# Graph convolutions as dense products with an adjacency table formed once, in a network of graph and feed-forward layers on one core

**Trace summary.** How to read it: one execution, slowest core, us unless ns; L and a number is a source line. 1 busy time by engine, 2 the same in 40 slices (tenths; PEclk the granted TensorE clock), 3 DMA queues, 4 the chain that set the end, 5 groups by cost and what they waited for, 6 DMA issues and landing times. The chain is left out here.

```text
span 6223.7 us, 82293 instructions
## 1 busy us (share of the span) xinstructions
PE 3503.8 (56%) x18807; PEld 2923.0 (47%) x18808; DVE 2734.1 (44%) x8170; ACT 933.1 (15%) x2389; POOL 2552.4 (41%) x2784
## 2 busy tenths in 40 slices
PE   0266656656666624675655557555655299355373
PEld 0255545545545514553542236455555288355362
DVE  4455555555555571222535661444444311444213
ACT  0122222222222201111001112100000133000020
POOL 1255356445536502455106641266466100565202
PEclk9877878877777767776556668766677599666696
DMA  3222222222222205211002227433333298333484
GB/s 93 80 81 82 62 86 83 63 82 82 77 70 83 83 19 167 52 49 23 1 0 81 85 75 255 151 89 91 83 91 89 64 317 292 89 90 84 128 258 145
DMA packets 415643, 618.71 MB, mean 99 GB/s; under 512 B 127843, under 2 KB 308744, under 8 KB 415048
## 3 DMA queue, kind: packets, MB, share of 16 engines
q0 software_dynamic: 127008, 318.58, 18.6%
q1 hardware_dynamic: 276450, 297.45, 15.1%
q10 hardware_dynamic: 12096, 1.73, 0.2%
HBM read 539.85 MB, written 83.07 MB: 100 GB/s over the span
## 5 line engine op out<-in xcount | busy, mean ns | idle before, releaser
L615 POOL DMA_INDIRECT gine_got<-gine_table,src x1056 | 999.7, 947 | 994.5 <-ACT gine_msg L724 425.2
L711 PE MATMUL gine_p_sum<-gine_hot,gine_msg 128*128 128x128 f32 x4224 | 899.2, 350 | 599.6 <-DVE gine_hot L741 349.5
L711 PEld LDWEIGHTS gine_p_sum<-gine_hot,gine_msg 128*128 128x128 f32 x4224 | 762.0, 254 | 738.1 <-ACT gine_msg L724 562.9
L615 POOL DMA_INDIRECT gcn_got<-gcn_table,src x792 | 749.4, 946 | 509.0 <-issue 189.0
L1409 PE MATMUL gcn_p_sum<-gcn_hot,gcn_got 128*128 128x128 f32 x3168 | 659.0, 382 | 508.5 <-issue 216.4
L1409 PEld LDWEIGHTS gcn_p_sum<-gcn_hot,gcn_got 128*128 128x128 f32 x3168 | 592.7, 283 | 574.8 <-issue 315.2
L745 DVE TENSOR_TENSOR gine_got<-gine_got,gine_p_edge 128x256 f32<-128x256 f32 x1056 | 440.1, 417 | 658.7 <-remote 433.6
L724 ACT ACTIVATE gine_msg<-gine_got 128x256 f32<-128x256 f32 x1056 | 439.9, 417 | 1277.6 <-DVE gine_got L745 944.0
L1427 DVE TENSOR_TENSOR gcn_acc<-gcn_acc,gcn_p_sum 128x256 f32 x792 | 332.8, 420 | 553.4 <-PE gcn_p_sum L1409 219.4
L752 DVE TENSOR_TENSOR stack_acc<-stack_acc,gine_p_sum 128x256 f32 x1056 | 438.8, 415 | 2.7 <-DVE stack_acc L752 0.5
L615 POOL DMA_INDIRECT attend_got<-h_table,hrow x264 | 257.9, 977 | 391.0 <-SPq L51 247.5
(11 more groups left out here) (373 smaller groups left out, 4053.7 us busy)
## 6 DMA issues: line engine op xcount, KB each, us to landing
ffn_w<-in_L_ffn_W SPq DMA_DIRECT2D x76, 1024.0 KB
ffn_w<-in_L_ffn_w SPq DMA_DIRECT2D x60, 1024.0 KB, 6.5
ffn_w<-in_L_ffn_w SPq DMA_DIRECT2D x92, 512.0 KB
gine_got<-gine_table,src POOLq DMA_INDIRECT x1056
h_table<-score_rows SPq DMA_DIRECT2D x15, 1024.0 KB
ffn_b<-in_L_ffn_b SPq DMA_DIRECT2D x114, 128.0 KB, 7.7
gcn_got<-gcn_table,src POOLq DMA_INDIRECT x792
gine_table<-ln_rows SPq DMA_DIRECT2D x8, 768.0 KB, 3.9
```

What stands on the lines that cost most here:

```text
L615: pool.indirect_dma_start(got[:, u, :], None, table, bass.IndirectOffsetOnAxis(ap=rows[:, c:c + 1], axis=0)).then_inc(gathered[u], 16)
L711: ins = nc.tensor.matmul(p_sum[u % 4][:, half * P:(half + 1) * P], msg[:, u % U, half * P:(half + 1) * P], hot[:, u % U, :], start=True, s ...
```

**Timings so far.**

| What | Value |
|---|---|
| Median of three runs | 6229.28 us |
| The profiled execution's own time | 6225.2 us |
| Its span | 6223.7 us |
| Instructions | 82,293 |
| TensorE products, busy | 3503.8 us (56%) |
| VectorE, busy | 2734.1 us (44%) |
| GpSimd, busy | 2552.4 us (41%) |
| ScalarE, busy | 933.1 us (15%) |
| Mean granted TensorE clock | 0.743 of full speed |
| DMA | 618.71 MB, mean 99 GB/s |

**Task.**

```python
src = jnp.concatenate([edge_index[0], jnp.arange(n)])
dst = jnp.concatenate([edge_index[1], jnp.arange(n)])
ew = jnp.concatenate([edge_weight, jnp.ones((n,), edge_weight.dtype)])
deg = jax.ops.segment_sum(ew, dst, num_segments=n)
dinv = jnp.where(deg > 0, jax.lax.rsqrt(deg), 0.0)
norm = dinv[src] * ew * dinv[dst]
h = x @ W
msg = norm[:, None] * h[src]
return jax.ops.segment_sum(msg, dst, num_segments=n) + b
```

**Patch.** The weighted adjacency, a 1920 x 1920 table of float32 in HBM, is formed once, and each graph convolution becomes a dense product with it. Three parts are new.

`pair_edges` runs after the sort: it compares the edges of a chunk with each other (a transpose of their keys and an equality), and one small bf16 product for each chunk sums the weights of equal (source, target) pairs and tells which edge comes first. In the same stage SyncE writes zeros over two tables.

`Adjacency.send` issues one accumulating scatter for each chunk by GpSimd, alternately into the two tables, with at most one for each table in flight. The 264 scatters are spread over stages in front of the graph convolutions: 12 in each of the four MLPs of the first layer, 28 in the ranking of tokens, 3 for each block of the first feed-forward layer, 16 in the relation scores, 10 in the run search, 62 in the peaks, 46 in the edge weights, and 2 for each block of the switch layer, until none is left.

`gcn_conv` takes the place of `scale_rows`, `gcn_edges` and `gcn_linear`: it scales, multiplies by W first, and then reads both tables in 45 pieces of 128 x 640, adds them by VectorE and multiplies them, five float32 products of 256 columns for each piece.

Besides, the loop of GpSimd in `expert_blocks` is written out instead of looped, the tile of a chunk is computed on all 128 partitions instead of one, and `attrs_t` is released after the relational attention.

```diff
+class Adjacency:
...
+    def blank(self, eng, g):
+        run = 480
+        wide = NP * NP // P // run
+        for table in self.tables:
+            eng.dma_start(table[0:NP * NP, :].rearrange("(p k f) o -> p k (f o)", p=P, f=run),
+                          g.zero_row[:, 0:run].unsqueeze(1).to_broadcast([P, wide, run])).then_inc(self.blanked, 16)
+    def send(self, pool, count):
+        for c in range(self.next, min(self.next + count, EC)):
+            n, earlier = c % 2, c // 2
+            if c == 0:
+                pool.wait_ge(self.blanked, 32)
+            if earlier:
+                pool.wait_ge(self.sent[n], 16 * earlier)
+            pool.indirect_dma_start(self.tables[n], bass.IndirectOffsetOnAxis(ap=self.place[:, c:c + 1], axis=0),
+                                    self.value[:, c:c + 1], None, compute_op=ALU.add).then_inc(self.sent[n], 16)
+        self.next = min(self.next + count, EC)
...
+def pair_edges(nc, g):
...
+        @block.sync
+        def _(sp):
+            adj.blank(sp, g)
...
+        @block.tensor
+        def _(pe):
+            pe.wait_ge(keyed, 1)
+            for b in range(B + 2):
+                if b < B:
...
+                    for k in range(G):
+                        c = b * G + k
+                        ins = nc.tensor.transpose(p_key[b % 4][:, k, :], key[:, c:c + 1].to_broadcast([P, P]), g.ident[:, :])
+                    ins.then_inc(spread, 1)
+                if b >= 2:
+                    pe.wait_ge(compared, b - 1)
+                    for k in range(G):
+                        c = (b - 2) * G + k
+                        ins = nc.tensor.matmul(p_sum[c // EK][:, c % EK, :], same[:, (b - 2) % 4, k, :], parts[:, c, :], start=True, stop=True)
+                    ins.then_inc(summed, 1)
+        @block.vector
+        def _(v):
...
+            for b in range(B):
+                v.wait_ge(spread, b + 1)
...
+                nc.vector.tensor_tensor(same[:, b % 4, :, :], p_key[b % 4][:, :, :],
+                                        key[:, b * G:(b + 1) * G].unsqueeze(2).to_broadcast([P, G, P]), ALU.is_equal).then_inc(compared, 1)
...
+            nc.vector.tensor_tensor(adj.value[:, :], total[:, :], code[:, :], ALU.mult)
...
+            nc.vector.tensor_scalar(adj.place[:, :], spot[:, :], dump[:, 0:1], None, ALU.add)
...
-def scale_rows(nc, g, x, y, acc, table, relu=False):
...
-def gcn_edges(nc, g, table, acc):
...
-def gcn_linear(nc, g, agg, w, b, z):
...
+def gcn_conv(nc, g, x, w, b, z, relu=False):
+    adj = g.adj
+    J, S = 3, T // 3
+    steps = [(j, t) for j in range(J) for t in range(T)]
+    RA = 8
...
+        @block.sync
+        def _(sp):
...
+            adj.arrived(sp)
+            for n, (j, t) in enumerate(steps):
+                if n >= RA:
+                    sp.wait_ge(used, n - RA + 1)
+                for view, to in zip(views, (a, a2)):
+                    sp.dma_start(to[:, n % RA, :], view[t, :, j * S * P:(j + 1) * S * P]).then_inc(a_in[n % RA], 16)
+        @block.tensor
+        def _(pe):
+            def turn(t):
...
+                for k in range(2):
+                    ins = nc.tensor.transpose(p_t[:, 0, k, :], y[:, t, k * P:(k + 1) * P], g.ident[:, :])
+                ins.then_inc(turned, 1)
+            def linear(t):
...
+                for k in range(2):
+                    ins = nc.tensor.matmul(p_h[t % 2][:, 0:D], yt[:, t, k, :], w_sb[:, k, :], start=(k == 0), stop=(k == 1))
+                ins.then_inc(lin_done, 1)
+            pe.wait_ge(loaded, 32)
+            turn(0)
+            linear(0)
+            turn(1)
+            for n, (j, t) in enumerate(steps):
+                if j == 0 and t + 1 < T:
+                    linear(t + 1)
+                if j == 0 and t + 2 < T:
+                    turn(t + 2)
+                pe.wait_ge(h_ready, t + 1)
+                pe.wait_ge(a_ready, n + 1)
+                for d in range(S):
+                    if j and t == 0:
+                        pe.wait_ge(taken, (j - 1) * S + d + 1)
+                    ins = nc.tensor.matmul(p_out[d][:, 0:D], a[:, n % RA, d * P:(d + 1) * P], h[:, t, :], start=(t == 0), stop=(t == T - 1))
...
+                ins.then_inc(used, 1)
...
+        @block.vector
+        def _(v):
...
+            for n, (j, t) in enumerate(steps):
+                v.wait_ge(a_in[n % RA], 32 * (n // RA + 1))
+                nc.vector.tensor_tensor(a[:, n % RA, :], a[:, n % RA, :], a2[:, n % RA, :], ALU.add).then_inc(a_ready, 1)
+                if j and t == 3:
+                    finish(j - 1)
+            finish(J - 1)
...
-            with pool.Fori(0, nb // 2) as i:
-                for u in range(2):
-                    pool.wait_ge(y_ready, i * 2 + (u + 3))
...
+            for n in range(nb):
+                u = n % 2
+                g.adj.send(pool, edges)
+                pool.wait_ge(y_ready, n + 3)
...
```

More of the change, by code:

```diff
@@ L153, in place_edges @@
     lane = ph.sb("lane", [EP, EJ])
-    chunk0 = ph.sb("chunk0", [1, EC])
-    passed, tile_of, first = ph.sb("passed", [1, EC, T]), ph.sb("tile_of", [1, EC]), ph.sb("first", [1, EC])
+    chunk0 = ph.sb("chunk0", [P, EC])
+    passed, first = ph.sb("passed", [P, EC, T]), ph.sb("first", [1, EC])
     drop, drop_sum = ph.sb("drop", [EP, EJ]), ph.sb("drop_sum", [EP, 1])
@@ L455, in _, with __init__, arrived @@
             store(act, nc.scalar.copy, 0, range(len(batches)))
+class Adjacency:
+    def __init__(self, nc, g, sb):
+        self.nc = nc
+        self.tables = [g.dram(f"adjacency{n}", [NP * NP + P, 1]) for n in range(2)]
+        self.place, self.value = sb("place", [P, EC], I32), sb("value", [P, EC])
+        self.blanked = nc.alloc_semaphore("adjacency_blanked")
+        self.sent = [nc.alloc_semaphore(f"adjacency_sent{n}") for n in range(2)]
+        self.next = 0
+    def blank(self, eng, g):
[14 more added lines that the diff above has]
+        self.next = min(self.next + count, EC)
+    def arrived(self, eng):
+        assert self.next == EC
+        for n in range(2):
+            eng.wait_ge(self.sent[n], 16 * (EC // 2))
@@ new lines, in pair_edges, with _ @@
+def pair_edges(nc, g):
+    adj = g.adj
+    with Phase(nc, "pairs") as ph:
+        B = EC // G
+        K = 3
+        EK = EC // K
+        key, srcf, present = ph.sb("key", [P, EC]), ph.sb("srcf", [P, EC]), ph.sb("present", [P, EC])
+        same = ph.sb("same", [P, 4, G, P], BF16)
+        parts, left = ph.sb("parts", [P, EC, 4], BF16), ph.sb("left", [P, EC])
+        power_i, inverse_i = ph.sb("power_i", [P, 1], I32), ph.sb("inverse_i", [P, 1], I32)
+        lane1, dump, total, code, spot = (ph.sb(n, w) for n, w in (
+            ("lane1", [P, 1]), ("dump", [P, 1]), ("total", [P, EC]), ("code", [P, EC]), ("spot", [P, EC])))
+        p_key = [ph.ps(f"p_key{b}", [P, G, P]) for b in range(4)]
+        p_sum = [ph.ps(f"p_sum{k}", [P, EK, 4]) for k in range(K)]
+        iota_made, keyed, spread, compared, summed = (ph.sem(x) for x in ("iota_made", "keyed", "spread", "compared", "summed"))
+        block = ph.block()
+        @block.sync
+        def _(sp):
+            adj.blank(sp, g)
+        @block.gpsimd
+        def _(pool):
+            nc.gpsimd.iota(power_i[:, :], [[0, 1]], base=190, channel_multiplier=-1,
+                           allow_small_or_imprecise_dtypes=True).then_inc(iota_made, 1)
+            nc.gpsimd.iota(inverse_i[:, :], [[0, 1]], base=64, channel_multiplier=1,
+                           allow_small_or_imprecise_dtypes=True).then_inc(iota_made, 1)
+        @block.tensor
[3 more added lines that the diff above has]
+                if b < B:
+                    if b >= 4:
+                        pe.wait_ge(compared, b - 3)
+                    for k in range(G):
[10 more added lines that the diff above has]
+        def _(v):
+            nc.vector.tensor_copy(srcf[:, :], g.src[:, :])
+            nc.vector.tensor_scalar(present[:, :], g.dst[:, :], 0.0, None, ALU.is_ge)
+            nc.vector.tensor_scalar(lane1[:, :], g.iota_part[:, :], 1.0, None, ALU.add)
+            nc.vector.tensor_scalar(dump[:, :], g.iota_part[:, :], float(NP * NP), None, ALU.add)
+            v.drain()
+            nc.vector.scalar_tensor_tensor(key[:, :], srcf[:, :], float(P), g.dst[:, :], ALU.mult, ALU.add)
+            v.drain()
+            nc.vector.scalar_tensor_tensor(key[:, :], key[:, :], lane1[:, 0:1], present[:, :], ALU.add, ALU.mult)
+            v.drain()
+            nc.vector.tensor_scalar(key[:, :], key[:, :], lane1[:, 0:1], None, ALU.subtract).then_inc(keyed, 1)
+            v.wait_ge(iota_made, 2)
+            nc.vector.tensor_scalar(power_i[:, :], power_i[:, :], 23, None, ALU.logical_shift_left)
+            nc.vector.tensor_scalar(inverse_i[:, :], inverse_i[:, :], 23, None, ALU.logical_shift_left)
+            split3(nc, v, g.weight[:, :], [parts[:, :, k] for k in range(3)], left[:, :])
+            nc.vector.tensor_copy(parts[:, :, 3], power_i[:, 0:1].bitcast(F32).to_broadcast([P, EC]))
+            v.drain()
```

(116 more changed lines are left out.)

47 lines of the change are left out of this document (27 added, 20 removed).

**Forecast.** The prediction took the serial gather loops of the three convolutions to lie wholly on the path. Removing 1270 us from 6229 and adding 450 (convolutions), 160 (pairing), 25 (zeros) and 20 (scatters) gave 5614; it predicted 5600 us, between 5430 and 5790.

**Effect.** The kernel now needs 11.7% less time.

The kernel takes 5496.5 us (median of 8 runs, 5490.26 to 5503.93) where it took 6223.9 us beside it (median of 8): a ratio of 0.8831, with a 95% interval of 0.882 to 0.8841. That is 727 us less. The profiled execution took 5485.68 us, with a span of 5484.2 us.

A forecast was written before the change was run, and what follows sets the result against it.

The forecast's parts named there:

- the chunk loop lay wholly on the path: Three old graph convolutions: 264 chunks each, one by one with engines waiting on one another; removing them saves about 1,270 us.
- a new convolution takes 145 to 155 us: Each dense convolution: table reading 103 us overlapped with TensorE's 114 us plus some 10 us of transposes; 450 us for three.
- The 20 us of start that the sum added: Each new convolution: a start of about 20 us, partly at the lower clock, included in its 145 to 155 us.
- the pairing stage takes 160 us: New pairing stage on the path: 264 chunks resembling the peaks loop's 0.45 us each, plus a second small product; 160 us.
- zeroing the tables costs about 25 us through the queue: Blanking the tables: 29.5 MB written into the queue that then carries the first node table, about 25 us more.
- the scatters mostly hide, with 20 us sticking out: 264 scatters on GpSimd, mostly placed where it had nothing to do; 20 us allowed for what sticks out.
- a scatter costs GpSimd about 1 us, like a gather: Each of the 264 scatters: about 1 us of GpSimd, taken from gathers at 749.4 us / 792.
- The strongest way to end slower: Scatter stages: each scatter takes about 5 us, two in flight; stages wait 800 us, giving about 6,400 us; slower: chance 0.04.
- The sum of 5614 us: Whole kernel: 6229 - 1270 + 450 + 160 + 25 + 20 = 5614 us, with 5600 us predicted.

**Why the prediction was right, and which terms were off.**

The main cause of the 727 us is the dense form of the three graph convolutions. With the table formed but the old gather loops put back, the kernel took 6379.2 us: the new convolutions are worth 883 us, and forming the table and the rest of the change cost 154 us.

- **That the chunk loop lay wholly on the path, about 1,270 us for three convolutions: right.** The two that stand alone took 423.8 and 420.6 us before and 125.9 and 125.3 us after, and the stretches that hold the first two and the third fell by 593.2 and 297.3 us.
- **That a new convolution takes 145 to 155 us, with TensorE and the reading of the tables overlapped: right in kind, 20 to 30 us too long.** TensorE bounds it, busy 117 of 126 us: 299.0 us for the 675 dense products, 0.443 us each as estimated (0.45), and with the linear products and transposes (51.5 and 19.4 us) 123.3 us a convolution. The 20 us of start that the sum added were mostly not there: the first dense product comes 10 us behind the first scaled tile, while TensorE already has the linear step. Reading one table instead of two left a convolution at 126.3 us. The Trainium skill, "FP8 and Floating Point Precision", TensorE Precision Notes, counts four passes through the array for a true float32 product; the trace agrees: 0.443 us at the granted 0.95 of 2.4 GHz are 1010 cycles for 256 columns, close to four for each.
- **That the pairing stage takes 160 us: wrong, it added 49.9 us.** The step that failed is the choice of the loop of the peaks stage, which also has 264 chunks, as its likeness: 0.45 us a chunk on TensorE for a float32 product, at clock 0.50. A transpose of the keys is one record where a float32 product is two, 0.16 us a chunk (41.2 us / 264), the second product is 0.06 us (16.8 / 264), and the clock was 0.90. VectorE's 66 comparisons (39.9 us) ran beside TensorE's work; VectorE was busy 48 of the 50 us and TensorE 42. The trace before told a transpose from a product: the input transposes of the feed-forward layers (`ffn_p_x`) were 228 records for 114 blocks with two each.
- **That zeroing the tables costs about 25 us through the queue: 27.0 us, but the number came out by luck.** The 25 us had no working. At the rate that the prediction took for reading as many bytes, 29.5 MB at 286 GB/s, the zeros last 103 us, and a pairing stage of 160 us would have covered them. In the run they kept the DMA engines full (share 1.02 to 1.03) from 267 to about 350 us, some 83 us, beside a stage of only 50. The queue explains only a part: with the zeros issued from ScalarE's queue the first edge product came 10.9 us sooner, and the other 16 us stayed: the first gather began 22 us behind the issue of the node table's write, while the DMA engines were still full. The whole kernel took 5470.1 us then, 26 us less by the medians; but a kernel run beside it, which read one table instead of two in the convolutions and had none of them shorter, took 5482.8 us, so about half of the 26 us is not shown to be the queue's. The Trainium skill, "DMA: Bandwidth & Descriptors", Issuing engines are not separate DMA queues, says that issuing from several engines saves only the time on the sequencer that issues, which it calls usually small. The trace agrees with the first: the small load behind the zeros was used 32.7 us after its issue began from the same queue and 6.7 us from the other (350.97 - 318.29 and 324.94 - 318.24), and 24.6 of these 26.0 us are the issue itself (24.89 and 0.33 us); small it was not.
- **That the scatters mostly hide, with 20 us sticking out: wrong, about 109 us stuck out.** Where GpSimd had nothing else to do they hid: 62 of them beside the stage called the peaks left that stage at 138 us. The step that failed is taking GpSimd's idle time for free time in the feed-forward layers too. The 54 scatters there added 29.4 us to the first feed-forward layer (the capacity layer) and 76.0 us to the switch layer; with these 54 left out the kernel took 5387.2 us. Two causes share this. In the switch layer GpSimd's loop was a serial chain of store and landing, 15.2 us for two blocks, and with two scatters in front of each store it became 10.1 us for one; issuing the scatters between the store and the wait for its landing gave back 48 us (5448.8 us). With that order VectorE no longer waited for GpSimd, but the switch layer's blocks still took 210 us instead of 161: TensorE waited 31.6 us for weights and bias, and its products took 10 us longer at a granted clock of 0.90 instead of 0.99. The DMA engines, which that layer already kept busy 0.92 of the time, were busy 43 us longer for the same 48.9 MB. That the traffic of the scatters is the cause of this part is read from those shares and waits; no run took the traffic away and kept GpSimd's instructions.
- **That a scatter costs GpSimd about 1 us, like a gather: too low, 1.55 us for the median one, and 1.86 us from one to the next.** Beside the peaks, where GpSimd was idle, it did not matter.
- **Not foreseen: the last feed-forward layer is 25.0 us shorter.** It is the store loop of GpSimd, written out instead of looped: with the loop put back in the two layers that send no scatters the kernel took 5521.1 us, 24.6 us more. In the profiled runs the last layer itself differed by 37.9 us; the rest stays open.
- **The strongest way to end slower, 5 us a scatter with two in flight, did not come:** beside the peaks, 62 went in 132 us, 59 of them at GpSimd's own pace and three behind a wait for an earlier one, 15.0 us in all.

The sum of 5614 us came out some 120 us too long, and that near only because its errors partly cancel, which is luck. Three made it too long: 110 us too much for pairing, 70 us too little for the gain of the convolutions, and the 25 us of the store loop that it did not have. One made it too short: 85 us too little for the scatters.

**What to carry to other kernels.**

Three sums over the same sparse pattern can be cheaper as dense float32 products, if the pattern's table is built once in time that an engine has to spare: here 883 us came back for 154 us, or about 180 us without the 25 us that the store loop gave. Before putting work into an engine's idle time, look at what ends that idle time: where it is the landing of the engine's own store in a serial loop, or where the DMA engines are already busy nearly all the time, the time is not free. When pricing a new loop from an old one, match the kind of instruction (a transpose or a product), the clock and what the other engines do beside it, not only the number of chunks. Where one term of a sum can hide behind another, as the zeros behind the pairing stage, price the two together.

**What the runs showed of the hardware.**

- An accumulating scatter of 128 elements of 4 bytes costs GpSimd 1.55 us (median of 264), against 0.95 us for a gather of 128 rows. Beside the peaks, with no other traffic, 62 of them took 0.20 of the DMA engines' time over 138 us, 0.45 us of all 16 engines each; beside weight loads at about 300 GB/s, 30 of them went with 43 us of additional DMA time, 1.4 us each.
- A store by GpSimd from a hardware loop, with a register address and a semaphore step ahead of it, started 0.76 us behind the end of the result that it waits for; one written out, with a fixed address and without that step, 0.30 us. In a layer of 46 blocks, where VectorE waited for GpSimd to free the buffer (38.8 us written out, 90.9 us looped), the loop cost 24.6 us by the medians. In the layer of 38 blocks ahead of it, where VectorE waited for TensorE instead, it cost nothing: 284.8 us between its first and last store either way.
- A small load that follows 29.5 MB of zeros in one queue held its issuing engine for 24.89 us; from another queue it was issued in 0.33 us. With the zeros there, a larger write from SyncE's queue still held back the first gather of its rows until 22 us after its issue, the DMA engines being full of zeros.
